# Four graph layers on one core: paired components, joined weights and biases outside TensorE in the node stages, and another split of the last edge stage

**Profiler page.** How to read it: one execution, slowest core, us unless ns; L and a number is a source line. 1 busy time by engine, 2 the same in 40 slices (tenths; PEclk the granted TensorE clock), 3 DMA queues, 4 the chain that set the end, 5 groups by cost and what they waited for, 6 DMA issues and landing times. The chain is left out here.

```text
span 7225.1 us, 107786 instructions
## 1 busy us (share of the span) xinstructions
PE 5055.8 (70%) x17655; PEld 3193.7 (44%) x17656; DVE 4456.3 (62%) x9901; ACT 2411.9 (33%) x6345; POOL 3422.9 (47%) x3323
## 2 busy tenths in 40 slices
PE   6875856665555777758866666757655678888864
PEld 4764744433332222223555444334433445555553
DVE  5563542222228999987337666359978458888834
ACT  0321310001116888865336652201100123333310
POOL 0027737767735555537347770047760045555500
PEclk9999998886668999989878888778978779999965
DMA  0221334440005666655248894158882122222200
GB/s 27 81 65 33 82 95 130 130 106 13 25 19 153 170 172 171 170 141 136 67 87 143 140 133 94 41 156 244 244 216 72 37 59 72 71 72 73 73 12 18
DMA packets 706237, 730.33 MB, mean 101 GB/s; under 512 B 393824, under 2 KB 528154, under 8 KB 705923
## 3 DMA queue, kind: packets, MB, share of 16 engines
q0 software_dynamic: 174976, 448.25, 25.4%
q1 hardware_dynamic: 461319, 267.68, 14.0%
q10 hardware_dynamic: 69888, 13.86, 0.9%
HBM read 630.03 MB, written 95.25 MB: 100 GB/s over the span
## 5 line engine op out<-in xcount | busy, mean ns | idle before, releaser
L845 POOL DMA_INDIRECT a_rows<-source,a_pair x1476 | 1498.8, 1015 | 803.1 <-issue 327.9
L870 PE MATMUL a_sums<-a_rows,ident 128*128 128x256 f32 (+1 forms) x2832 | 1050.9, 518 | 49.0 <-DVE a_rows L970 46.6
L862 PE MATMUL a_near<-own,a_hot_t 128*128 x726 | 335.8, 547 | 699.2 <-DVE a_hot_t L918 698.8
L870 PEld LDWEIGHTS a_sums<-a_rows,ident 128*128 128x128 f32 x2832 | 613.7, 223 | 474.4 <-issue 169.9
L1713 POOL DMA_INDIRECT e_rows<-table_up,e_idx x532 | 591.1, 1111 | 462.6 <-DMA e_rbf<-in_rbf_t 315.8
L900 ACT ACTIVATE a_rows<-a_rows,a_power 128x128 f32<-128x128 f32 (+1 forms) x2420 | 785.3, 409 | 7.8
L926 DVE TENSOR_TENSOR a_mixed<-a_rows,a_near 128x1024 f32<-128x1024 f32 (+1 forms) x360 | 567.9, 1578 | 192.1 <-DMA a_rows<-source,a_pair 178.3
L688 POOL DMA_INDIRECT by_dst_slots<-by_dst_pairs,by_dst_place x440 | 468.6, 1065 | 166.0 <-issue 140.0
L862 PEld LDWEIGHTS a_near<-own,a_hot_t 128*128 128x128 f32 x726 | 120.2, 206 | 903.3 <-issue 901.7
L401 PE MATMUL e_sums<-e_rows,e_hot 128*128 x1056 | 366.7, 500 | 213.0 <-POOLq L377 196.6
L688 POOL DMA_INDIRECT by_row_slots<-by_row_pairs,by_row_place x416 | 416.8, 1002 | 137.4 <-issue 136.0
(11 more groups left out here) (510 smaller groups left out, 10104.3 us busy)
## 6 DMA issues: line engine op xcount, KB each, us to landing
a1v_part<-parts SPq DMA_DIRECT2D x125, 256.0 KB, 2.6
parts<-a_part SPq DMA_DIRECT2D x120, 256.0 KB
parts<-a_part SPq DMA_DIRECT2D x234, 128.0 KB
sd_key_r<-by_dst_key_cols SPq DMA_DIRECT2D x110, 256.0 KB, 3.2
sr_key_r<-by_row_key_cols SPq DMA_DIRECT2D x104, 256.0 KB, 3.3
a_rows<-source,a_pair POOLq DMA_INDIRECT x1476, 4.8
a_near_r<-by_dst_near_f SPq DMA_DIRECT2D x252, 64.0 KB, 5.3
a2v_part<-parts SPq DMA_DIRECT2D x125, 128.0 KB, 2.1
```

Source lines behind the costliest of these rows:

```text
L845: pool.indirect_dma_start(out=rows[b][:, j, :], out_offset=None, in_=table, in_offset=bass.IndirectOffsetOnAxis(ap=pair[b][:, j, 1:2], axi ...
L862: nc.tensor.matmul(near[b % 2][:, 0:W], hot_t[b % 2][:, 0, :], own[:, bass.ds(w, 1), :].rearrange("p a c -> p (a c)"), start=True, stop=False)
L870: nc.tensor.matmul(sums[b % 2][:, 0:W], m.ident[:, :], rows[b][:, j, V0:V0 + W], start=(j == 0), stop=(j == J - 1)).then_inc(pe_s.sem, 1)
```

**Starting point.**

| | us |
|---|---|
| median of 3 runs | 7237.0 (7232.89 to 7244.78) |
| profiled execution | 7226.95, span 7225.1 |
| TensorE / VectorE / ScalarE / GpSimd busy | 5055.8 / 4456.3 / 2411.9 / 3422.9 |
| features' load alone (`load_nodes`) | 1018.88 to 1032.54 |
| first edge stage (`edge_sums`) | 1032.5 to 1600 |
| `nodes_att` n1, n2, n3 (stretches around them) | 3500 to 3680, 4530 to 4750, 5640 to 5830 |
| last edge stage (`edge_messages`) | 5830 to 6901, VectorE busy 869.56, TensorE 932.16, ScalarE 367.20 |
| last node stage (`nodes_3`) | 6901 to 7225, TensorE busy 154.25, granted clock 0.57 |
| one step of the last edge stage on ScalarE | first silu begins 6891.64, third begins 6894.81 (0.38 long), the four copies 6895.10 to 6896.81 |

**Reference program.**

```python
# layer 2 (attention): projections with biases
q = (h @ Wq + bq) * scaling; k = h @ Wk + bk; v = h @ Wv + bv
# layer 1, second convolution: scores of x_l[src] + x_r[dst] from
xl = h @ W2l; xr = h @ W2r      # score = a2 . leaky_relu(xl[src] + xr[dst])
# layer 3, per edge (tpw: an MLP of the 16 edge features; C = 64)
m0e = tpw[:, 0] * x0 * sh0 + tpw[:, 3] * einsum('ecx,ex->ec', x1, sh1) * inv3
m1e = tpw[:, 1] * x0 * sh1 + tpw[:, 2] * x1 * sh0
msg0, msg1 = segment_sum(m0e, rcv), segment_sum(m1e, rcv)
# layer 3, per node
A0 = msg0 @ W_lin0; A1 = einsum('ncx,cd->ndx', msg1, W_lin1)
vv = sum(A1 * A1, -1)
B0, B1 = polynomials of A0 and vv (times A1)
o0 = B0 @ WB0 + sc0; o1 = einsum('ncx,cd->ndx', B1, WB1) + sc1
```

**Modification.**

- `edge_messages`: the three vector components times the harmonics move from one VectorE product to twelve ScalarE activations of 64 columns a step; their sum moves behind, into the products; VectorE adds the scalar part into the message, and TensorE's four matmuls of it go.
- `nodes_3`: components are transposed and multiplied in pairs, with block-diagonal weights (GpSimd clears the tiles before the weights land).
- `nodes_att`: in n1 both weight matrices are joined into one 512-column operand, and the linear part of the scores is a VectorE reduction of the finished rows; in n2 VectorE adds the biases, from rows broadcast over the partitions. VectorE's loop is unrolled there, each chunk's late work behind the next chunk's norm, and the store waits for it.
- `load_nodes` goes; its three transfers stand on SyncE's queue at the beginning of `edge_sums`.

```diff
@@ edge_sums, block.sync: @@
+            sp.dma_start(m.xs[:, :, :], m.inputs["x"].rearrange("(w p) d -> p w d", p=P)).then_inc(nodes_in, 16)
+            sp.dma_start(att["a1"][:, :], row_everywhere(m.inputs["L1_a1"])).then_inc(nodes_in, 16)
+            sp.dma_start(att["a2"][:, :], row_everywhere(m.inputs["L1_a2"])).then_inc(nodes_in, 16)
             drive(sp, o, front)
+            sp.wait_ge(nodes_in, 48)
@@ nodes_att @@
+        joint = w_in is not None and not b_in and sum(widths) <= 512
+        lin = next_att is not None and not joint
+        late = next_att is not None and joint or bool(b_in)
+        w_all = one("w_in", [P, KI, sum(widths)]) if w_in else None
...
+                if late:
+                    sp.wait_ge(lows.sem, lows.at(f"low{CW - 1}", c))
+                    settle(sp)
                 sp.dma_start(chunk_rows(table, c), stage[:, :, :]).then_inc(stored, 16)
...
                     project(pe, pe_s, act_s, c, lambda kc, w: x_t[:, kc * CW + w, :],
-                            [pieces(w_sb[o], KI, 0, widths[o]) for o in range(2)], [b[:, :] for b in b_sb], ring, ones_row[:, :])
+                            [pieces(w_all, KI, 0, sum(widths))] if joint else [pieces(w_sb[o], KI, 0, widths[o]) for o in range(2)],
+                            None, ring, None)
...
+            def biases(c):
+                for w in range(CW):
+                    dve.wait_ge(act_s.sem, act_s.at(f"proj{w}_1", c))
+                    nc.vector.tensor_tensor(stage[:, w, 0:widths[0]], stage[:, w, 0:widths[0]], b_sb[0][:, :], ALU.add)
+                    mine = own[:, c * CW + w, 0:widths[1]]
+                    nc.vector.scalar_tensor_tensor(mine, b_sb[1][:, :], own_scale, mine, ALU.mult, ALU.add).then_inc(lows.sem, 1)
+
+            def low(c):
+                for w in range(CW):
+                    dve.wait_ge(act_s.sem, act_s.at(f"proj{w}_0", c))
+                    dve.wait_ge(lows.sem, lows.at(f"low{w}", c) - 1)
+                    nc.vector.tensor_tensor_reduce(low_products[:, :], stage[:, w, 0:widths[0]], next_att[0][:, :], SLOPE, 0.0, ALU.mult, ALU.add,
+                                                   stage[:, w, widths[0]:widths[0] + 1]).then_inc(lows.sem, 1)
...
+            if late:
+                finish = biases if b_in else low
+                for c in range(CHUNKS):
+                    chunk_of(c)
+                    if c:
+                        finish(c - 1)
+                finish(CHUNKS - 1)
@@ edge_messages @@
-                    mm = nc.tensor.matmul(sums[b % 2][:, 0:C3], hot[b][:, j, :], scalar_part[b][:, j, :], start=False, stop=True,
-                                          skip_group_check=True)
... (ScalarE, ahead of by_sh0)
+                for j in range(J):
+                    for t in range(3):
+                        ins = nc.scalar.activation(by_sh[b % 2][:, j, t, :], rows[b][:, j, (t + 1) * C3:(t + 2) * C3], ACT.Copy, scale=sh[b][:, j, t + 1:t + 2])
+                ins.then_inc(act_f.sem, 1)
... (VectorE, front)
-                dve.wait_ge(gathered[b], 16 * J * (i + 1))
-                x = rows[b][:, :, :].rearrange("p j (t c) -> p j t c", t=4)
-                link("by_sh", nc.vector.tensor_tensor(by_sh[b % 2][:, :, :, :], x[:, :, 1:4, :], sh[b][:, :, 1:4].unsqueeze(3).broadcast_to([P, J, 3, C3]), ALU.mult))
-                link("dot2", ...)
-                nc.vector.tensor_tensor(dot[b % 2][:, :, :], ...)
... (VectorE, products)
-                dve.wait_ge(dve_f.sem, dve_f.at("dot", k))
+                dve.wait_ge(act_f.sem, act_f.at("by_sh", k))
+                link("dot2", ...)
+                link("dot", ...)
...
-                nc.vector.scalar_tensor_tensor(scalar_part[b][:, :, :], t[:, :, 3, :], float(3 ** -0.5), dot[b % 2][:, :, :], ALU.mult, ALU.mult).then_inc(dve_b.sem, 1)
+                link("tp3", nc.vector.scalar_tensor_tensor(scalar_part[:, :, :], t[:, :, 3, :], float(3 ** -0.5), dot[b % 2][:, :, :], ALU.mult, ALU.mult))
+                link("m0", nc.vector.tensor_tensor(message[b][:, :, 0, :], message[b][:, :, 0, :], scalar_part[:, :, :], ALU.add))
@@ nodes_3 @@
+                    half = slice(i % 2 * C3, (i % 2 + 1) * C3)
+                    load(w_lin[half, i // 2, half], m.inputs["L3_W_lin1"] if i else m.inputs["L3_W_lin0"])
...
-                        for i in range(4):
+                        for i in range(2):
                             for w in range(CW):
-                                mm = nc.tensor.transpose(turn[0:C3, i * CW + w, :], (b if phase else a)[:, w, i, :], m.ident[:, :])
+                                mm = nc.tensor.transpose(turn[:, i * CW + w, :], (b if phase else a)[:, w, 2 * i:2 * i + 2, :].rearrange("p i c -> p (i c)"),
+                                                         m.ident[:, :])
...
-                            for i in range(4):
-                                mm = nc.tensor.matmul(flat[:, w, i, :], turned[:, i * CW + w, :], (w_b if phase else w_lin)[:, i, :], start=True, stop=True)
+                            for i in range(2):
+                                mm = nc.tensor.matmul(flat[:, w, 2 * i:2 * i + 2, :].rearrange("p i c -> p (i c)"), turned[:, i * CW + w, :],
+                                                      (w_b if phase else w_lin)[:, i, :], start=True, stop=True)
...
-                    nc.scalar.copy(turned[:, :, :], turn[0:C3, :, :]).then_inc(act_s.sem, 1)
+                    nc.scalar.copy(turned[:, :, :], turn[:, 0:2 * CW, :]).then_inc(act_s.sem, 1)
```

More of the change, by code:

```diff
@@ L317, in buffer_of, with edge_sums @@
     return eng.value_load(o.bk[0:1, bass.ds(k, 1)], min_val=0, max_val=NB - 1)
-def edge_sums(nc, m, o, tag, table, W, total, attr):
+def edge_sums(nc, m, o, tag, table, W, total, attr, att):
     with ExitStack() as ctx:
@@ L335, in edge_sums @@
         merges = Stages(sem("merges"), ["merged"])
-        zeroed, ready = sem("zeroed"), sem("ready")
+        zeroed, ready, nodes_in = sem("zeroed"), sem("ready"), sem("nodes_in")
         block = ctx.enter_context(nc.Block())
@@ L1468, in nodes_att @@
         extra = table.shape[-1] - widths[0]
-        if next_att:
+        joint = w_in is not None and not b_in and sum(widths) <= 512
+        lin = next_att is not None and not joint
+        if lin:
             w_lin = LinearWeights(one, KI, LH, next_att[2])
+        if next_att and joint:
+            low_products = one("low_products", [P, next_att[2]])
         bias_row = one("bias", [P, bias.shape[-1]])
         ones_row = one("ones", [1, P])
-        w_sb = [one(f"w{o}", [P, KI, n]) for o, n in enumerate(widths)] if w_in else [one("w3", [C3, 4, 2, C3])]
-        b_sb = [one(f"b{o}", [1, n]) for o, n in enumerate(widths)] if b_in else []
+        w_all = one("w_in", [P, KI, sum(widths)]) if w_in else None
+        w_sb = [w_all[:, :, sum(widths[:o]):sum(widths[:o + 1])] for o in range(2)] if w_in else [one("w3", [C3, 4, 2, C3])]
+        b_sb = [one(f"b{o}", [P, n]) for o, n in enumerate(widths)] if b_in else []
         nb = NormBuffers(one)
@@ L1481, in nodes_att @@
         weights_in, stored, ready, lin_ready = sem("weights"), sem("stored"), sem("ready"), sem("lin_ready")
-        n_outs = 2 if w_in else 1
+        n_outs = 2 if w_in and not joint else 1
         first = ["y_t", "out"] if w_out is not None else []
-        pe_s = Stages(sem("pe"), first + ["x_t"] + (["lin"] if next_att else []) + project_stages(n_outs))
-        act_s = Stages(sem("act"), first[:1] + (["c_std"] if residual else []) + ["x_t"] + (["lin"] if next_att else []) + project_stages(n_outs))
+        pe_s = Stages(sem("pe"), first + ["x_t"] + (["lin"] if lin else []) + project_stages(n_outs))
+        act_s = Stages(sem("act"), first[:1] + (["c_std"] if residual else []) + ["x_t"] + (["lin"] if lin else []) + project_stages(n_outs))
         dve_s = Stages(sem("dve"), ["taken", "biased"]
                        + (["xr"] + norm_stages("c") + ["kept"] if residual else ["relu"]))
+        late = next_att is not None and joint or bool(b_in)
+        lows = Stages(sem("lows"), [f"low{w}" for w in range(CW)])
         block = ctx.enter_context(nc.Block())
@@ L1502, in _ @@
             for o, t in enumerate(b_sb):
-                load(t[:, :], b_in[o].rearrange("(a n) -> a n", a=1))
+                load(t[:, :], row_everywhere(b_in[o]))
             if w_out is not None:
@@ L1543, in _ @@
                 pe.wait_ge(dve_s.sem, dve_s.at("c_normed" if residual else "relu", c))
-                pe.wait_ge(act_s.sem, act_s.at("lin" if next_att else "x_t", c - 1))
+                pe.wait_ge(act_s.sem, act_s.at("lin" if lin else "x_t", c - 1))
                 settle(pe)
@@ L1586, in _ @@
                     act.wait_ge(pe_s.sem, pe_s.at(f"proj{w}_0", c))
-                    if w_in:
+                    if joint:
+                        nc.scalar.copy(stage[:, w, 0:widths[0]], ring[:, w % 3, 0:widths[0]])
```

(53 more changed lines are left out.)

**Effect.** Change in run time: -2.7%.

The changed kernel took 7038.11 us (7032.47 to 7043.69), against 7239.2 us for the kernel before on the same chip: a ratio of 0.9726, 95% interval 0.9714 to 0.9739, or 198 us less (0.0274 x 7239.2). This ratio is not that of the two medians, so "us less" (what the ratio leaves of the time before) can differ by some us from their difference.

What follows compares the result with a forecast made beforehand. The prediction held that no single engine bounds the kernel and summed stages that follow one another: 5 + 73 + 38 + 43 + 11 = 170 us less. It forecast 7067 us, range 7000 to 7135.

Steps and rivals of the forecast that it cites:

- Last node stage: Serial chain at the low clock: transposes and matmuls halve in count, copies get shorter; 14.7 us five times, 73 us.
- nearly the same pitch at the low clock: Last node stage: sets of transposes (4.24 us) and matmuls (8.19 to 8.79) halve in count at nearly unchanged pitch.
- Second layer's node stage: TensorE busy nearly throughout; the linear part's 39.4 us go, joined weights save little, about 1 us shows at the end: 38 us.
- Third stage: Third node stage: the bias matmuls, 51.5 us, go; less a possible store delay, 43 us gained.
- The held-back store: Third node stage: VectorE's additions behind the next chunk's norm may hold the store, and so ScalarE, 1 or 2 us a chunk.
- Last edge stage: Thirteen steps in 100 us, 7.7 us each; ScalarE's round becomes 7.7 us too, so only about 5 us are gained.
- the bottleneck moves to ScalarE: Last edge stage: twelve small activations (3.3 us), four copies (1.7) and a silu chain (about 2.7) make ScalarE's round 7.7 us.
- the half microsecond that the sum of durations promised: Last edge stage: VectorE loses the 0.951 us product, gains an addition near 0.42 us; its round shortens about half a microsecond.
- TensorE's four small matmuls: Last edge stage: TensorE loses four small matmuls of 0.257 us a step.
- The small activations' price: Last edge stage: pitch of a 64-column ScalarE activation, estimated at 0.27 us from 0.32 (128-wide) and 0.43 (256-wide).
- The loss of 213 us: Last edge stage: at 0.409 us per activation, ScalarE's round is 9.3 us, 133 steps lengthen, kernel 7280 us; slower: chance 0.05.
- Features' load: The load stood alone for 13.7 us; beside the gathers it costs at most a few: 11 us gained.

**Why the prediction was right in its time, and wrong about two of its five terms.**

The forecast was 7067 us (7000 to 7135), 170 us less; measured were 7038.11, 198 us less. The main cause is as forecast: the node stages, where nothing hides TensorE's instructions, lost many of them. With the last node stage's change alone the kernel took 0.9894 of the time before (77 us less), with that of the layers' node stages alone 0.9892 (78 us), together 155 of the 198 us. The last edge stage's change alone gave 30 us and the features' load 4 (within its noise); the four make 189, and the 9 us that are missing lie within the intervals of the ratios. The traces put 8 us of difference into the fourth layer's node stage, whose code is untouched and whose time was 181 or 189 us from one kernel to another.

That the sum of the terms came so close is in part luck: the last edge stage gave 25 us more than forecast and the second layer's node stage 8 more, the third's 9 less and the features' load 7 less.

- Last node stage, 73 us forecast, 77 measured alone and 81.2 between the traces. Right: transposes and matmuls halved in number, copies halved in width, nothing hid them. The reason given for the size, nearly the same pitch at the low clock, holds for most of it: at a granted clock of 0.50 a set of 20 paired matmul instructions took 4.63 us and one of 40 narrow ones 8.79, 0.232 and 0.220 us each. What the sum left out is a clock that rose: four of the ten sets ran at 1.00 and took 2.49 us, which gave some 9 of the 48.5 us saved in these sets. With every paired matmul issued twice the clock rose further (0.55 over the stage before, 0.64 after, 0.71 with the doubling), and the doubling cost 20.8 us where 40 to 46 were expected. The Trainium skill, "TensorE: Matmul & The Clock Gate", section "What's actually happening", says that this clock has two states, 1.2 and 2.4 GHz. The trace agrees: sets of the same 20 instructions took 4.63 us at a granted clock of 0.50 and 2.49 at 1.00.
- Second layer's node stage (joined weights, no linear part on TensorE), 38 us forecast, 46 between the traces. Right in kind. Its chunks came at 32.7 us before and 23.8 after; of those 8.9 us the linear part is 7.6 to 8.4, and the joined weights' wider matmuls add about 1 (17.4 to 19.1 us a chunk instead of 19.5 to 20.4). Little was to be had by joining, as was said.
- Third stage (biases on VectorE), 43 us forecast, 34 between the traces. The held-back store was foreseen and under-sized. VectorE adds the biases only behind the next chunk's norm, so the store starts late, and ScalarE, which reuses the staging tile, waits for it. The timeline of ScalarE after:

```profile
4513.77 1.23 ACT L1596 COPY n_x_t<-n_turn 128x1280 f32<-128x1280 f32 x1 [4.69 <-PE n_turn L1566]
...
4537.18 1.23 ACT L1596 COPY n_x_t<-n_turn 128x1280 f32<-128x1280 f32 x1 [4.69 <-PE n_turn L1566]
...
4549.44 0.59 ACT L1607 COPY n_stage<-n_ring 128x512 f32<-128x512 f32 x1 [11.03 <-DMA source<-n_stage]
...
4567.36 1.23 ACT L1596 COPY n_x_t<-n_turn 128x1280 f32<-128x1280 f32 x1 [4.68 <-PE n_turn L1566]
```

  The chunk with no store ahead of it took 23.4 us, the next 30.2, nearly 7 more where 1 or 2 had been allowed. TensorE stood 4.6 us with its three banks full. The clock hid a part of this miss: from one of these copies to the next the kernel before took 33.2, 41.7, 33.2 and 36.9 us, the 41.7 and 36.9 at a granted clock of 0.66 and 0.78 and the 33.2 at 0.86, and the kernel after 23.4, 30.2, 30.5 and 30.8. Over these four chunks the matmuls that went give 39 us and the slow chunks of before 12 more, and the held store takes 21 back. Why the two chunks had the lower clock stays open.
- Last edge stage, 5 us forecast, 30 measured alone (ratio 0.9958). Wrong in mechanism: the step "the bottleneck moves to ScalarE" failed. With a third of the new activations left out of the changed kernel the stage took 1043.8 us instead of 1041.6. VectorE kept the step, 7.2 us before and after, because links and waits took back the half microsecond that the sum of durations promised. The gain stood in a term that was only mentioned, TensorE's four small matmuls: with them left out of the kernel before, and nothing else, the stage fell from 1072.7 to 1047.2 us, 25.5 of the 31.1 us. VectorE waits for these sums once in four steps, 89.2 us in all before, 59.8 after and 64.5 with the four left out.
- The small activations' price, 0.27 us forecast, was 0.247. The Trainium skill, "ScalarE: Activation LUTs", section "What ACT_TABLE_LOAD costs", has a formula: 186 ns and 0.833 ns per column with immediates, 93 ns more for a pointer operand, 93 ns of overlap between neighbours. By it an estimate is 332 ns for one and 239 ns of pitch; the trace agrees within 8 ns, with a median of 334 ns and a pitch of 247. The loss of 213 us, feared in the prediction, took the mean of one (409 ns) for a pitch.
- Features' load, 11 us forecast; alone it measured 0.9995 (0.9984 to 1.0006), 4 us less, with an interval that just reaches 11. The stretch of 13.7 us did go, but the first gather came 10.8 us sooner, the last 6.9, and the second layer's first row sum 0.2 (on average over all traces with and without the stretch 3 us). The step that failed is that all but a few of these us stay to the end; whether sharing the DMA engines or chance took them, no run here separates.

**What to carry to other kernels.**

In a serial stage, sum TensorE's instructions and halve their number by filling the array's rows and columns, which gave some 39.5 us here at an unchanged clock; wider instructions may also bring the higher clock (some 9 us here), which a count at a fixed pitch does not show. In a pipelined stage, read the binding engine start to start over one whole round of the loop, its end too: a link or a wait put in the place of a long instruction can eat its saving, and the wait at the loop's end may hold more than all the steady steps give. Work moved behind a stage's next norm also moves the store, and with it whoever reuses the staging tile: count from the store's landing.

**What was not expected of the hardware.**

In the kernel before, TensorE worked through each set of 40 fp32 matmul instructions with 64 rows and 64 columns without a pause, 8.19 to 8.80 us long, and stayed at or close to 1.2 GHz: the granted clock was 0.54 and 0.50 over two of these sets, and the ten are all of about this length. As many instructions with 128 rows and 128 columns, in the same place of the chunk, had a granted clock of 0.66 over the first set of a pair (6.57 to 6.93 us) and of 1.00 over the second (4.73 us). So the clock rose within the first wide set, while in each narrow set it was at the lower level or fell to it early and stayed there, although they took longer. In the kernel before it rose only late in some of the transposes that stand between the two sets of a pair (0.62 over 3.73 us behind the first of the two), and it was low again early in the next narrow set. Whether the rows, the columns or both make the difference, no run here separates.
